# Sample weighting divided by halves between ScalarE and VectorE in a deformable-attention kernel

### What does this kernel compute?

```python
q_feat  = bilinear_sample(feature_map, grid)          # 1024 queries per image
queries = q_feat @ W_q.T
off     = (gelu(layer_norm(q_feat @ W_o1 + b_o1)) @ W_o2 + b_o2) * 4.0
sampled = bilinear_sample(feature_map, grid + off)    # 8 points per query: four corner pixels, weighted and added
keys, values = sampled @ W_k.T, sampled @ W_v.T
attn = softmax(sum_d(queries * keys) / sqrt(8))       # over the 8 points, for each of 8 heads
h = attn @ values
h = concat([h, txt])
h = h + mixer(layernorm(h))                           # linear recurrence and 10 taps
h = h + experts(layernorm(h))                         # router, top 2 of 6
```

### What was edited?

ScalarE scales the first four points (16 units) of every tile, eight units before the exponential of slot t and eight after it, all for tile t+3. VectorE weights the last four points of every tile in one instruction. The addition of the first half waits for ScalarE, that of the second for VectorE.

```diff
--- before.py
+++ after.py
@@ -57,7 +57,7 @@
 SM_SCALE = float(HD) ** -0.5
 
 
-SCALED = [2, 2, 2, 0, 0, 0, 2, 2]
+BY_ACT = POINTS // 2
 TURN_FIRST = (5, 6)
 GATHER = 16 * POINTS
 
@@ -116,7 +116,6 @@
 
 OFFSET_STEPS = 33
 CORNER_STEPS = 4
-SHARES = 2
 SUM_SHARES = 2
 NORM_STEPS = 26
 ROUTE_STEPS = 19
@@ -757,15 +756,15 @@
                     act.wait_ge(t_full, 2 * n + half + 1)
                     nc.scalar.activation(sT[t % 2][:, 4 * half:4 * half + 4, :], tbank[:, half], ACT.Copy).then_inc(t_moved, 1)
 
-            def scale_samples(b, par, t):
-
-                if SCALED[t]:
+            def scale_samples(n, b, par, t, half):
+
+                if half == 0:
                     act.wait_ge(gather_in[t], GATHER * (b + 1))
                     act.wait_ge(offset_step, (b + 1) * OFFSET_STEPS)
-                for j in range(4 * SCALED[t]):
+                for j in range(2 * BY_ACT * half, 2 * BY_ACT * (half + 1)):
                     at = G[:, t, j * CH:(j + 1) * CH]
                     op = nc.scalar.activation(at, at, ACT.Copy, scale=w4[par][:, t, j:j + 1])
-                if SCALED[t]:
+                if half == 1:
                     op.then_inc(g_scaled, 1)
 
             def exponential(n):
@@ -892,22 +891,30 @@
                 queries_out(0, 0)
                 gelu_exponential(0)
                 turned_hidden(0)
-                scale_samples(0, 0, 0)
-                scale_samples(0, 0, 1)
+                scale_samples(0, 0, 0, 0, 0)
+                scale_samples(0, 0, 0, 0, 1)
+                scale_samples(1, 0, 0, 1, 0)
+                scale_samples(1, 0, 0, 1, 1)
                 move_samples(0, 0)
-                scale_samples(0, 0, 2)
+                scale_samples(2, 0, 0, 2, 0)
+                scale_samples(2, 0, 0, 2, 1)
                 move_samples(1, 1)
                 act.wait_ge(consts_in, 16 * len(CONSTS))
 
             def body(b, par, nxt, nxt2):
+                def scale(t, half):
+                    n = TILES * b + t + 3
+                    if t < TILES - 3:
+                        scale_samples(n, b, par, t + 3, half)
+                    elif nxt:
+                        scale_samples(n, b + 1, 1 - par, t + 3 - TILES, half)
+
                 for t in range(TILES):
                     before(b, par, t, nxt)
+                    scale(t, 0)
                     exponential(TILES * b + t)
                     after(b, par, t, nxt)
-                    if t < TILES - 3:
-                        scale_samples(b, par, t + 3)
-                    elif nxt:
-                        scale_samples(b + 1, 1 - par, t + 3 - TILES)
+                    scale(t, 1)
                     if nxt or t < TILES - 2:
                         move_samples(TILES * b + t + 2, (t + 2) % TILES)
 
@@ -1091,24 +1098,22 @@
                         V.tensor_tensor(qc[:, x, at], qc[:, x, at], corner_w[:, x, at], ALU.mult).then_inc(qc_weighted, 1)
                         yield
 
-            def weight_samples(n, b, par, t, share):
+            def weight_samples(n, b, par, t):
+                dve.wait_ge(gather_in[t], GATHER * (b + 1))
+                dve.wait_ge(offset_step, (b + 1) * OFFSET_STEPS)
+                at = 4 * BY_ACT
+                view = G[:, t, :].rearrange("p (k c) -> p k c", c=CH)[:, at:, :]
+                V.tensor_tensor(view, view, w4[par][:, t, at:].unsqueeze(2).to_broadcast([P, 4 * POINTS - at, CH]),
+                                ALU.mult).then_inc(g_weighted, 1)
+
+            def sum_samples(n, b, t, share):
+
                 if share == 0:
-                    dve.wait_ge(gather_in[t], GATHER * (b + 1))
-                    dve.wait_ge(offset_step, (b + 1) * OFFSET_STEPS)
-                first = SCALED[t] if share == 0 else POINTS // 2
-                at, to = 4 * first, 2 * POINTS * (share + 1)
-                view = G[:, t, :].rearrange("p (k c) -> p k c", c=CH)[:, at:to, :]
-                V.tensor_tensor(view, view, w4[par][:, t, at:to].unsqueeze(2).to_broadcast([P, to - at, CH]),
-                                ALU.mult).then_inc(g_weighted, 1)
-
-            def sum_samples(n, b, t, share):
-
-                dve.wait_ge(g_weighted, SHARES * n + share + 1)
-                if share == 0:
-                    if SCALED[t]:
-                        dve.wait_ge(g_scaled, b * sum(k > 0 for k in SCALED) + sum(k > 0 for k in SCALED[:t + 1]))
+                    dve.wait_ge(g_scaled, n + 1)
                     if due(2 * (n - 1)):
                         dve.wait_ge(t_full, 2 * (n - 1))
+                else:
+                    dve.wait_ge(g_weighted, n + 1)
                 half = slice(share * POINTS // 2, (share + 1) * POINTS // 2)
                 view = G[:, t, :].rearrange("p (k x c) -> p k x c", x=2, c=2 * CH)[:, half]
                 V.tensor_tensor(g2[t % 2][:, half], view[:, :, 0, :], view[:, :, 1, :], ALU.add).then_inc(g_summed, 1)
@@ -1403,8 +1408,7 @@
                 drain([positions(0, 0)])
                 drain([weight_corners(1)])
                 for t in range(2):
-                    for share in range(SHARES):
-                        weight_samples(t, 0, 0, t, share)
+                    weight_samples(t, 0, 0, t)
                     for share in range(SUM_SHARES):
                         sum_samples(t, 0, t, share)
                 dve.wait_ge(consts_in, 16 * len(CONSTS))
@@ -1412,11 +1416,11 @@
             def body(b, par, nxt, nxt2):
                 slots = slot_chains(b, par, nxt, nxt2)
 
-                def weigh(n, t, share):
+                def weigh(n, t):
                     if t < TILES - 2:
-                        weight_samples(n + 2, b, par, t + 2, share)
+                        weight_samples(n + 2, b, par, t + 2)
                     elif nxt:
-                        weight_samples(n + 2, b + 1, 1 - par, t + 2 - TILES, share)
+                        weight_samples(n + 2, b + 1, 1 - par, t + 2 - TILES)
 
                 def add_up(n, t, share):
                     if t < TILES - 2:
@@ -1432,11 +1436,10 @@
                     scores_sum(n)
                     fill(chains, 2)
                     scores_max(n)
-                    weigh(n, t, 0)
                     chains = chains + mid
                     fill(chains, 2)
                     scores_shift(n)
-                    weigh(n, t, 1)
+                    weigh(n, t)
                     chains = chains + late
                     fill(chains, 1)
                     attend(n)
```

### What does the profiler show before the change?

One profiled execution on the slowest core, in us unless ns is written; L12 is line 12 of the kernel. 1 busy time (PEld: TensorE's weight loads), 2 busy tenths in 40 slices (PEclk: granted clock), 3 DMA queues, 4 the chain that ended last, 5 costly groups with the idle time before them and its releaser, 6 DMA issues.

```text
span 1681.3 us, 29174 instructions
## 1 busy us (share of the span) xinstructions
PE 1366.6 (81%) x8672; PEld 1090.2 (65%) x8672; DVE 1362.5 (81%) x4066; ACT 720.5 (43%) x1937; POOL 1103.2 (66%) x1036
## 2 busy tenths in 40 slices
PE   2345677988889888989889888988888888989897
PEld 1345575767667676767667666767667576867564
DVE  3487888989898988989797988989898898988422
ACT  0212335354544536354544535453544535453532
POOL 2777777776767677776757677676767677672000
PEclk9967788999999999999899999999999999999999
DMA  4333433343333334243333334233333333231000
GB/s 126 106 113 95 124 93 125 93 109 107 94 114 99 117 94 127 79 119 100 101 103 100 109 95 130 75 103 112 101 103 98 118 92 108 80 104 39 5 6 9
DMA packets 75337, 160.70 MB, mean 96 GB/s; under 512 B 38689, under 2 KB 40225, under 8 KB 72993
## 3 DMA queue, kind: packets, MB, share of 16 engines
q0 software_dynamic: 49152, 134.28, 27.4%
q1 hardware_dynamic: 26016, 24.39, 4.7%
HBM read 154.09 MB, written 4.51 MB: 94 GB/s over the span
## 4 chain that ended last, share of the span: by engine, by line
POOL 32%; PE 22%; issue 21%; DVE 18%; ACT 4%; DMA 3%; DVEq 1%; SPq 0%; POOLq 0%; ACTq 0%
POOL G L415 32%; PE pA L441 4%; PE ring L577 3%; PE kv L473 3%; DMA G<-in_fm_rows,idx 3%; PE ring L598 3%; PE ring L586 2%; DVE g L1114 2%; PE ring L573 2%; DVE av L1144 2%; DVE G L1101 2%; DVE states L1215 1%; ACT G L767 1%; DVE prodk L1119 1%; DVE prodv L1137 1%
## 5 line engine op out<-in xcount | busy, mean ns | idle before, releaser
L415 POOL DMA_INDIRECT G<-in_fm_rows,idx x1024 | 1095.9, 1070 | 422.9 <-issue 307.3
L473 PE MATMUL kv<-wkv,sT 128*128 128x128 f32 x2048 | 289.8, 300 | 130.6 <-DVE prodv L1137 121.0
L473 PEld LDWEIGHTS kv<-wkv,sT 128*128 128x128 f32 x2048 | 267.5, 211 | 168.2 <-DVE prodv L1137 157.0
L1101 DVE TENSOR_TENSOR G<-G,w 128x1024 f32<-128x1024 f32 (+1 forms) x256 | 269.7, 1054 | 41.6 <-DMA G<-in_fm_rows,idx 41.5
L767 ACT ACTIVATE G<-G,w 128x64 f32<-128x64 f32 x640 | 161.2, 334 | 238.8 <-DMA G<-in_fm_rows,idx 238.7
L821 ACT ACTIVATE a<-ring,b 128x384 f32<-128x384 f32 x288 | 165.4, 579 | 180.4 <-PE ring L577 106.2
L573 PE MATMUL ring<-X,w 128*128 128x384 f32 x288 | 127.1, 547 | 81.0 <-ACT a L821 29.9
L1114 DVE TENSOR_TENSOR g<-G 128x512 f32<-128x512 f32 x256 | 174.6, 683 | 0.6 <-ACT G L767 0.6
L758 ACT ACTIVATE sT<-tbank 128x512 f32<-128x512 f32 x256 | 137.1, 585 | 77.6 <-PE tbank L462 77.3
L462 PE MATMUL tbank<-ident,g 128*128 128x128 f32 x1024 | 143.9, 283 | 28.3 <-DVE g L1114 28.3
L462 PEld LDWEIGHTS tbank<-ident,g 128*128 128x128 f32 x1024 | 123.6, 148 | 46.7 <-DVE g L1114 32.6
(11 more groups left out here) (134 smaller groups left out, 2102.3 us busy)
## 6 DMA issues: line engine op xcount, KB each, us to landing
qc<-in_qcorn SPq DMA_DIRECT2D x16, 1024.0 KB, 5.7
G<-in_fm_rows,idx POOLq DMA_INDIRECT x1024
out<-fin SPq DMA_DIRECT2D x32, 96.0 KB, 2.3
corner_w<-in_wtab SPq DMA_DIRECT2D x1, 1024.0 KB, 6.9
out<-fin SPq DMA_DIRECT2D x16, 64.0 KB
w<-in_w_in SPq DMA_DIRECT2D x2, 192.0 KB, 2.6
H<-in_txt SPq DMA_DIRECT2D x16, 19.2 KB
out<-fin SPq DMA_DIRECT2D x16, 19.2 KB
```

The costliest lines, as they stand in the source:

```text
L415: nc.gpsimd.indirect_dma_start(out=G[:, t, k * 4 * CH:(k + 1) * 4 * CH], out_offset=None, in_=fm_rows, in_offset=bass.IndirectOffsetOnAxis ...
L473: mm = nc.tensor.matmul(kv[:, k, :], sT[t % 2][:, k, :], wkv[:], start=True, stop=True)
L1101: V.tensor_tensor(view, view, w4[par][:, t, at:to].unsqueeze(2).to_broadcast([P, to - at, CH]), ALU.mult).then_inc(g_weighted, 1)
```

### How fast was the old version?

| | |
|---|---|
| device time, median of 3 | 1683.78 us (1680.67 to 1683.87) |
| the profiled execution | 1683.14 us, span 1681.3 us |
| TensorE matmul | 1366.6 us busy, 81% |
| VectorE | 1362.5 us, 81% |
| ScalarE | 720.5 us, 43% |
| GpSimd | 1103.2 us, 66% |
| chain that ended last | POOL 32%, PE 22%, issue 21%, DVE 18%, ACT 4%, DMA 3% |

### Did it help?

The kernel now needs 12.9% more time.

The changed kernel takes 1899.84 us (1898.31 to 1902.13), the one before 1683.82 us (1680.67 to 1685.04): a ratio of 1.129, 95% interval 1.127 to 1.131. It is 216 us slower, where 1740 us was predicted.

The account below looks back on a forecast made before the run. It took a loop through VectorE's next-batch index as the bound: 6.9 us later, less 4.3, plus part of 2.0 at four exponentials, given as 4 to 6 per batch; 4 taken, 15 x 4 = 60 us, so 1740 us, range 1675 to 1795.

Parts of the forecast that it names:

- The loop: VectorE's next-batch index, behind tile 4's attention product and ScalarE's exponentials, sets the pace: 93.6 us per batch; GpSimd waits 115.0 us.
- The wait for the gather: At tile 0's exponential, units waiting for tile 3's last gather delay its start from 811.61 to 818.5, 6.9 us later.
- the price of the units: ScalarE's eight units put 2.0 us before each of four later exponentials; a quarter to a half of that counts.
- The credit for VectorE: From tile 0's exponential to the index, VectorE's shorter weighting saves 3 x 1.22 + 0.68 = 4.3 us.
- The prediction's way to the other side: VectorE has other work while exponentials are late; its 7 us per batch count, near 1640 us; faster given 0.18.
- the 4 to 6 it gave: Net slowdown per batch left after wait, units and VectorE's saving: 4 to 6 us, an estimate, of which 4 was taken.

### Why the direction was right and the size wrong

The change made the kernel slower, 1899.84 us against 1683.82 us, where 1740 us with a range to 1795 had been forecast.

**Main cause.** The change puts too much of ScalarE's time ahead of an exponential that VectorE needs. ScalarE works through its program in order, and from one exponential to the next it now has eight scaling units, the copy of the turned samples and eight more units to do. That is 16 units for every tile, about 4.0 us (before: eight, 2.0 us, in five tiles of eight and none in three), to save VectorE 0.68 or 1.22 us. VectorE cannot go on without the exponential, and its program makes the index on which the next batch's gathers wait. With 14 of the 16 units left out and every wait kept in place, the changed kernel took 1711 us instead of 1900 (ScalarE then scales 16 units per batch; it scaled 40 before and 128 in the changed kernel). The second cause is the new order: the first eight units wait for a gather in front of the exponential. That wait alone, put into the kernel before, cost 89 us. With both taken away, and VectorE's new share kept, the kernel took 1594 us; with the wait left in it took 1711 us, with the units left in 1799 us, both slower than before.

**The loop was named rightly.** The prediction said that the index of the next batch sets the pace, through the exponential and the attention product of tile 4. The index came every 93.6 us before and 106.8 us after, which is 197 of the 215 us by which the span grew, and GpSimd stood 352 us for it instead of 115 us.

**The wait for the gather was sized about right, but put in the wrong slot.** The forecast was 6.9 us, at the exponential of tile 0. In the changed kernel's trace it binds first at slot 5, where the tile three ahead is tile 0 of the next batch: exponential after units, units after gathers, gathers after the index that was made a slot earlier. The exponential starts 15.1 us after the index there, against 7.4 us in the kernel before, 7.7 us more. In the runs the wait made the period 98.8 instead of 93.6 us with the shares of the kernel before (5.2 us), and 94.9 instead of 88.0 us with two units per tile (6.9 us). As the slot was another, the agreement in size is in part luck. The landing is part of this loop: a gather of 128 KB lands 2.7 us after its issue (median of the changed kernel):

```profile
G<-in_fm_rows,idx POOLq DMA_INDIRECT x1024, 2.7
```

The Trainium skill, page DMA: Bandwidth & Descriptors, section Anatomy of one DMA — SWDGE (gpsimd) path, gives about 2.0 us of fixed time and bytes / 436e3 us for one DMA; for these 128 KB that is 2.3 us by estimate. The trace's time is 0.4 us longer.

**The step that failed is the price of the units.** The prediction counted only the eight units in front of the exponential, only in four slots, and let a quarter to a half of their 2.0 us count: 2 to 4 us per batch. The eight units behind the exponential it put at nothing. They are on the same path, since they stand in front of the copy of the samples and so of the next exponential; moving all 16 behind the exponential without a new wait still left 1799 us. The period was 100.3 us with 16 units behind and 88.0 us with two: 12.3 us per batch for 14 units per tile, 26 us of ScalarE's busy time, so a little under half of the time given to ScalarE came out in the end. With the wait in place the same 14 units made 11.9 us (106.8 against 94.9). Whether eight stood in front or behind, without the wait, made no difference (1793 and 1799 us). The price is not spread evenly: on average over twelve batches of the changed kernel's trace VectorE stood 11.5 us per batch for the exponentials of slots 1 to 4, 8.8 us of it in slots 1 and 2, against 1.1 us in the kernel before. In slots 0 to 2 the kernel before had scaled nothing on ScalarE. Beside the units ScalarE is busy there for 6.5, 7.1 and 9.2 us, counted from one exponential to the next (mean of twelve batches of that kernel's trace), and for 1.3 to 4.7 us in the other slots; the even division filled the full slots too.

**The credit for VectorE came through only where ScalarE was light.** The prediction took 4.3 us per batch off for its shorter weighting. In the changed kernel VectorE did lose 91 us of work, but stood 359 us for the exponential, 319 us more than before. With two units per tile and no wait the period was 88.0 us, 5.6 us shorter than before, and the time 1594 us, 5% faster (that run also has 24 units per batch fewer than the kernel before, so not all of it is VectorE's). The prediction's way to the other side, VectorE's saving in full and a time near 1640 us, was thus real, but ScalarE's price was larger. Step by step the periods are 93.6 - 5.6 + 6.9 for the wait + 11.9 for the 14 units = 106.8 us. The prediction's own terms, 6.9 - 4.3 and 2 to 4, add up to 4.6 to 6.6 us and not to the 4 to 6 it gave, a slip that is small beside the 13 us measured.

The Trainium skill, page Perfetto Trace Analysis, section Optimizing Scalar/DVE Operations, says that "if DVE is saturated, offloading some work to Scalar (or even GPSIMD) may make sense". In this kernel VectorE was 81% busy, high if not saturated, and ScalarE 43%, and the offload lost 13%: the lower share was no room, because the work stood in front of an exponential that VectorE waits for.

What stays open: how the units' price divides between the copy of the samples and the exponential itself, and how much of either cause's price is TensorE's lower clock (last section), was not measured apart.

### What carries over to other kernels?

Price work moved to a less busy engine by what stands behind it in that engine's program, not by its busy share: here 4.0 us of units stood ahead of a 0.25 us exponential, for at most 1.22 us saved. Look at each slot, too: an uneven division that seems arbitrary may spare the slots in which the engine has other work. A semaphore wait that moves ahead of another engine's operand can close a loop with no work added (89 us here); follow it round to where the awaited data come from, into the next batch. Two such causes overlap, so undo each alone, and both together.

### What did the hardware show beside this?

The longer waits also slowed TensorE. The changed kernel by windows: the stall of slot 5, the projections of samples to keys and values that follow, and the same 16 projections in a later slot (us; busy PE, PEld, DVE, ACT, POOL; granted clock; DMA share; GB/s):

```profile
882.50:890.30 7.80, 0.14 (x1) 0.00 (x0) 0.72 (x2) 2.54 (x10) 5.97 (x7) 0.69 0.35 99
890.33:894.11 3.78, 3.78 (x17) 3.78 (x18) 3.78 (x11) 0.00 (x0) 2.87 (x4) 0.50 0.35 101
...
941.46:943.51 2.05, 2.05 (x18) 2.05 (x19) 2.05 (x6) 1.05 (x4) 1.75 (x2) 1.00 0.41 118
```

The two groups of projections, with TensorE's idle time before them:

```profile
890.33 3.78 PE L472 MATMUL kv<-wkv,sT 128*128 128x128 f32 x16 [7.68 <-DVE prodv L1142]
...
941.46 2.05 PE L472 MATMUL kv<-wkv,sT 128*128 128x128 f32 x16 [2.01 <-DVE prodv L1142]
```

After TensorE had stood 7.7 us behind the late exponential, the granted clock was 0.50 (1.2 GHz) and the projections took 3.78 us; after 2.0 us of idle time the clock was 1.00 (2.4 GHz) and they took 2.05 us. On average over twelve batches the projections took 3.8 us in slot 5 and 3.4 and 2.9 us in slots 1 and 2, against 2.1 to 2.2 us in the same slots of the kernel before. Over the execution the granted clock is 0.903 after and 0.948 before. So part of what is booked above under the wait and the units is this: here a stall was paid once while it lasted and again in what followed it. If all of it lay on the path, it would be 1.7 + 1.2 + 0.8 = 3.7 of the 13 us per batch, an estimate from these averages.
